# Experts: the gather of the third unit ahead in front of each scatter, in place of the second ahead

### Which function is being tuned?

```python
def _L0_ffn_ref(x, Ws, bs, W1, b1, W2, b2):       # 8192 tokens, D=128, E=8 experts, F=512
    k = int(CAPACITY_FACTOR * N / E)              # 1024 tokens of each expert
    route_prob = jax.nn.softmax(xf @ Ws + bs, axis=-1).T
    route_vals, routes = jax.lax.top_k(route_prob, k)
    xin = xf[routes]
    h = jax.nn.gelu(jnp.einsum('ekd,edf->ekf', xin, W1) + b1[:, None, :])
    out = jnp.einsum('ekf,efd->ekd', h, W2) + b2[:, None, :]
    out = out * route_vals[..., None]
    final = jnp.zeros((N, D), dtype=x.dtype).at[routes.reshape(-1)].add(out.reshape(-1, D))
...
x = x + 0.5 * _L0_ffn_ref(_layernorm(x), ...)
x = x + _L0_attn_ref(_layernorm(x), ...)
x = x + 0.5 * _L0_ffn_ref(_layernorm(x), ...)
```

### What was edited?

In front of scatter u GpSimd's queue holds gather u+3 in place of gather u+2, and three gathers, in place of two, stand ahead of the loop. The last three scatters, in place of two, have no gather in front of them. The ring stays at four buffers, and all the waits stay as they are written.

```diff
 RING = 4
-AHEAD = 2
+AHEAD = 3
...
             def _(pool):
                 for u in range(AHEAD):
                     gather(pool, u)
                 for u in range(UNITS):
                     if u + AHEAD < UNITS:
                         gather(pool, u + AHEAD)
                     scatter(pool, u)
```

### What does the profiler show before the change?

How to read it: one execution, slowest core, us unless ns; L and a number is a source line. 1 busy time by engine, 2 the same in 40 slices (tenths; PEclk the granted TensorE clock), 3 DMA queues, 4 the chain that set the end, 5 groups by cost and what they waited for, 6 DMA issues and landing times. The chain is left out here.

```text
span 1294.9 us, 24781 instructions
## 1 busy us (share of the span) xinstructions
PE 938.2 (72%) x10256; PEld 704.4 (54%) x10256; DVE 705.1 (54%) x1555; ACT 511.9 (40%) x741; POOL 427.5 (33%) x295
## 2 busy tenths in 40 slices
PE   4833797778705289788988998888783439797864
PEld 3833565555503266666675757565653436575643
DVE  6466623331147877967896779655344673432210
ACT  1232132222228486657665756443422412222221
POOL 0000578888721201020102010200000006788885
PEclk9999998889857599999998899989885557988987
DMA  7360233333350111040212111212002012433342
GB/s 202 104 138 1 63 57 65 71 57 63 36 122 1 33 30 29 13 98 19 49 37 66 35 36 35 66 35 50 19 12 47 1 37 41 74 59 63 56 63 26
DMA packets 106445, 68.21 MB, mean 53 GB/s; under 512 B 26145, under 2 KB 101025, under 8 KB 106273
## 3 DMA queue, kind: packets, MB, share of 16 engines
q1 hardware_dynamic: 59072, 44.63, 13.1%
q0 software_dynamic: 22528, 17.32, 10.5%
q10 hardware_dynamic: 24736, 4.72, 2.0%
HBM read 36.62 MB, written 25.69 MB: 48 GB/s over the span
## 5 line engine op out<-in xcount | busy, mean ns | idle before, releaser
L544 POOL DMA_INDIRECT f_e_rows<-normed,f_e_idx x128 | 142.9, 1116 | 183.4 <-DVE f_e_idx L508 145.0
L586 ACT ACTIVATE f_e_hid<-f_e_psH,f_e_we 128x512 f32<-128x512 f32 x128 | 88.0, 687 | 226.9 <-PE f_e_psH L618 224.6
L516 DVE TENSOR_TENSOR f_e_res<-f_e_psO,f_e_we 128x512 f32<-128x512 f32 x32 | 22.1, 692 | 262.4 <-PE f_e_psO L628 262.4
L628 PE MATMUL f_e_psO<-f_e_we,f_e_hid 128*128 128x128 f32 x1024 | 137.8, 300 | 5.4 <-ACT f_e_hid L586 5.3
L618 PE MATMUL f_e_psH<-f_e_rowsT,f_e_we 128*128 128x512 f32 x256 | 138.9, 676 | 1.4 <-ACT f_e_rowsT L579 1.3
L628 PEld LDWEIGHTS f_e_psO<-f_e_we,f_e_hid 128*128 128x128 f32 x1024 | 134.4, 215 | 9.9 <-ACT f_e_hid L586 9.9
L557 POOL DMA_INDIRECT out<-f_e_res,f_e_idx x64 | 104.7, 1635 | 27.8 <-issue 19.0
L557 POOL DMA_INDIRECT x<-f_e_res,f_e_idx x64 | 103.9, 1623 | 27.4 <-issue 18.3
L618 PEld LDWEIGHTS f_e_psH<-f_e_rowsT,f_e_we 128*128 128x128 f32 x256 | 49.2, 212 | 67.9 <-ACT f_e_hid L586 42.5
L597 PE MATMUL f_e_psL<-f_e_ids,f_e_hot 128*128 128x16 bf16 x1024 | 66.7, 207 | 20.2 <-DVE f_e_hot L501 20.2
L1817 POOL TENSOR_TENSOR m_xin<-m_xin,m_h 128x1024 f32<-128x1024 f32 x8 | 19.4, 2425 | 181.5 <-DVE m_inc L1040 181.5
(11 more groups left out here) (316 smaller groups left out, 1908.8 us busy)
## 6 DMA issues: line engine op xcount, KB each, us to landing
f_e_we<-in_expert_w SPq DMA_DIRECT2D x16, 578.0 KB, 3.9
f_r_xs<-in_x SPq DMA_DIRECT2D x8, 512.0 KB, 6.3
normed<-f_r_xn ACTq DMA_DIRECT2D x8, 512.0 KB, 4.4
m_a<-x SPq DMA_DIRECT2D x8, 512.0 KB, 4.8
m_xin<-x SPq DMA_DIRECT2D x8, 512.0 KB, 5.2
m_Y<-m_YP SPq DMA_DIRECT2D x16, 256.0 KB, 3.7
m_X<-m_XP SPq DMA_DIRECT2D x64, 64.0 KB, 2.5
out<-m_xin SPq DMA_DIRECT2D x8, 512.0 KB, 3.2
```

The source lines that it names most:

```text
L516: dve.tensor_tensor(res[k][:], psO[u % 2][:].rearrange("p (c d) -> p c d", d=P), bc(we[e % 2][:, B2_AT:EXPERT_ROW], 1, [P, UCOLS, P]), ALU ...
L544: pool.indirect_dma_start(rows[k][:, n, :], None, normed[:, :], bass.IndirectOffsetOnAxis(idx[:, e, at:at + 1], 0)).then_inc(gathered[k], 16)
L586: act.activation(hid[k][:, f, :], psH[f % 2][:], ACT.Gelu_apprx_tanh, bias=we[e % 2][:, B1_AT + f:B1_AT + f + 1]).then_inc(hid_ready, 1)
L628: last = pe.matmul(psO[u % 2][:, n * P:(n + 1) * P], hid[u % 2][:, f, n * P:(n + 1) * P], we[e % 2][:, W2_AT + f * P:W2_AT + (f + 1) * P], ...
```

### How fast was the old version?

| | |
|---|---|
| time, median of 3 | 1297.78 us (1296.9 to 1298.51) |
| profiled execution | 1297.05 us, span 1294.9 us |
| busy: PE / DVE / ACT / POOL | 938.2 / 705.1 / 511.9 / 427.5 us |
| gathers (L544), 128 | 142.9 us, 1116 ns each |
| scatters (L557), 64 + 64 | 103.9 + 104.7 us, 1623 and 1635 ns each |
| the first expert stage on POOL | 137.35 us to 361.56 us |
| the second expert stage on POOL | 1066.26 us to 1287.11 us |

### What was expected?

GpSimd's own queue, issuing 16 gathers and 16 scatters, was taken to set each expert stage's time. Saving one gather per stage, 2 x 5.1 = 10.2 us plus a few tenths, gave 1287.2 us, between 1282 and 1291.5.

### Did it help?

Faster: a run takes 1.0% less time than it did.

The kernel with the change takes 1286.4 us (median of 4, 1285.11 to 1287.12) against 1298.14 us beside it: a ratio of 0.99, 95% interval 0.9873 to 0.9927. In a second comparison the ratio was 0.9901 (0.9874 to 0.9928). One execution of the kernel before in that comparison took 4241.28 us and is left out, as the ratios go by fast executions alone. The profiled execution has a span of 1283.0 us, 11.9 us under that of before.

What follows compares the result with a forecast made beforehand.

Steps and rivals of the forecast that it cites:

- its sum: Both expert stages: 2 x 5.1 = 10.2 us saved, with a few tenths from the last scatter.
- The main cause: Start of each expert stage: a gather fills GpSimd's idle time awaiting VectorE's result; about 5.1 us off each stage.
- the second gap: GpSimd's idle time before each stage's second scatter, 1.33 and 1.57 us; unit 4's gather was to run ahead of that scatter.
- the 0.30 us step: GpSimd's queue from the second scatter on: indirect transfers follow each other with only this step between them.
- the waits for earlier scatters to land: GpSimd's queue in the expert stages: these waits were forecast to stay; no size given.
- A few tenths from the last scatter: End of the expert stages: a few tenths of a us saved on top of 10.2 us.
- The way to the other side: Gathers beside VectorE's comparisons stretch them: 12 x 2 x 0.8 = 19 us lost, about 1307 us; slower had chance 0.04.

### Why was the prediction right, and where its sum was off?

The time was forecast as 1287.2 us, from one gather (about 5.1 us) saved in each of two expert stages; measured were 1286.4 us and 11.7 us of gain. The two stages gave 9.1 us of it in one profiled execution and 10.2 us in another. The rest has no term in the forecast, so that the total came within 1 us of it is in part luck.

**The main cause is as forecast: GpSimd's idle time while the first results of a stage are awaited is filled with a gather that it must issue anyway.** The wait ahead of the first scatter fell from 4.45 to 0.62 us and from 4.60 to 0.30 us, and the stages became 4.98 and 4.15 us shorter, 5.61 and 4.58 us in a second profiled execution. GpSimd's issuing time in both stages stayed, 351.5 us before and 351.9 us after. With the longer lead in front of the first three scatters alone, the stages became 8.31 us shorter; with it in front of all but the first two, 1.43 us. The gain lies at the start of the stage, and not in a better supply of TensorE through all the units.

**That the second gap must be fed too** was part of the forecast (the gather of unit 4 ahead of the second scatter). With the lead in front of the first scatter alone, the idle time only moved: 6.00 and 5.81 us ahead of the second scatter, stages 4.82 us longer, a ratio of 1.0006 (0.9979 to 1.0033).

**Where the sum was off.** The prediction let the second scatter of the first stage start at 174.33 us as before, with its wait of 1.33 us gone. It started at 175.64 us and still waited 1.34 us, for its result came 1.3 us later: TensorE began the first transposes at 147.18 instead of 146.60 us and its first multiplies up took 6.04 instead of 5.37 us. Timeline of PE, before and then after:

```profile
146.60 1.12 PE L607 MATMUL f_e_psT<-c_ident,f_e_rows 128*128 128x128 f32 x4 [2.88 <-DMA f_e_rows<-normed,f_e_idx]
148.39 5.37 PE L618 MATMUL f_e_psH<-f_e_rowsT,f_e_we 128*128 128x512 f32 x8 [0.68 <-ACT f_e_rowsT L579]
```

```profile
147.18 1.12 PE L607 MATMUL f_e_psT<-c_ident,f_e_rows 128*128 128x128 f32 x4 [3.37 <-DMA f_e_rows<-normed,f_e_idx]
148.97 6.04 PE L618 MATMUL f_e_psH<-f_e_rowsT,f_e_we 128*128 128x512 f32 x8 [0.68 <-ACT f_e_rowsT L579]
```

That is no price of the change: with the change in the second stage alone, and so the first stage left as it was, the second scatter started at 175.15 us, 38.22 us behind the first gather as with the whole change (38.21 us, and 36.98 us before), and the wait ahead of the first was 5.60 instead of 4.45 us. The forecast had taken the times of one execution for fixed. In the second stage the second scatter stood where it was forecast (36.08 us behind the first gather, 36.17 us before), but issuing took 1.3 us longer (175.2 us after 173.9 us), and 4.15 us of gain were left. The forecast also has GpSimd run with only the 0.30 us step from the second scatter on, and counts the waits for earlier scatters to land apart, as staying: one long one near the end of each stage did stay (2.65 and 2.68 us before, 2.75 and 2.69 us after). A few tenths from the last scatter were right: its waits of 0.71 and 0.70 us became 0.30 us.

**The way to the other side did not come.** More gathers might have fallen beside VectorE's comparisons, where they stretch (1.78 us against 1.02 us); 19 us were feared. Gathers took 73.7 and 69.2 us in the stages before, 72.0 and 71.3 us after. The 2.1 us more in the second stage are no price of the change either: with the change in that stage alone its gathers took 68.8 us.

**What stays open.** The stretch between the two stages, which the prediction left out, was shorter too: 701.77 and 702.09 us with the whole change, 704.70 us before. In the five kernels with parts of the change it took 704.12 to 710.60 us, 707.52 us in the one where nothing ahead of it was changed. So variation alone can make the difference of 2.9 us. The median time of the kernels with parts of the change also came out up to 2.9 us worse (the longer lead in front of two scatters) and 3.4 us better (in front of one) than their stages, and single executions of the kernel before went from 1291.97 to 1305.19 us in one comparison. But the whole change was low in both executions, and whether it favours that stretch was not settled.

In the trace the difference arises late in it: GpSimd's instructions stand within 0.2 us of each other up to some 160 us behind the end of the first stage; at 540 us the kernel with the change is 2.5 us behind, and it gains 5.4 us in the mixer's last turn. That turn can be short without the change: it took 67.70 us before and 62.30 us after, 64.29 us in the second execution of the whole change, and 64.02 us with the change in the second stage alone, where nothing ahead of it was changed. The windows from 545 to 620 us behind the end of the first stage show TensorE at a higher granted clock after the change, 0.91 against 0.86 (means of the window). That does not settle it: the clock there was 0.88 in the second execution of the whole change, and 0.92 with the change in the second stage alone, whose stretch was the longer one, 707.52 us. Before, after, the whole change again, and the second stage alone (us, then busy time of PE, PEld, DVE, ACT, POOL, then granted clock, DMA share and GB/s):

```profile
906.60:981.60 75.00, 56.47 (x884) 42.23 (x884) 31.93 (x83) 24.64 (x29) 2.35 (x1) 0.86 0.08 23
```

```profile
901.70:976.70 75.00, 55.56 (x906) 41.75 (x905) 33.14 (x84) 26.50 (x30) 2.35 (x1) 0.91 0.13 37
```

```profile
900.70:975.70 75.00, 55.64 (x892) 42.52 (x892) 32.21 (x84) 26.09 (x30) 2.35 (x1) 0.88 0.11 31
```

```profile
905.90:980.90 75.00, 59.43 (x935) 45.97 (x933) 31.99 (x80) 25.30 (x28) 4.70 (x2) 0.92 0.13 37
```

### What carries over to other kernels?

Here, in an in-order queue that was otherwise full, one more step of lookahead was worth the idle time ahead of the first dependent steps and little more. In another such queue, look for those two or three waits in the engine's timeline, and check that the item moved up has its inputs by then. An item moved into the first gap has to be followed by another for the next: here the idle time otherwise only moved on. A large fall in another engine's wait need not be a gain: with the longer lead from the third scatter on, TensorE's wait for rows in the second stage fell from 32.1 to 23.6 us, and the stage took 220.85 us as before.

### What did the runs show of the hardware that was not expected?

A scatter's row ends well before its data are in memory: with the longer lead in front of the first two scatters alone, the third followed the second without a gather between, and waited 2.51 and 2.63 us for the first two to land. That took back part of the gain. The Trainium skill, in "Perfetto Trace Analysis", section "DMA Instruction — SWDGE (GPSIMD)", says that such a row ends when the last descriptor is generated and not when the data have moved; the trace agrees, with those 2.51 and 2.63 us.

The mixer, with the same code in all the runs, took with the choice of tokens between 701.77 and 710.60 us. An effect of 5 us per stage is seen at once in the stage's own timeline and only with many runs in the whole time: the kernel with the longer lead in front of the first two scatters had 6.96 us less in its stages, and a ratio of 0.9964, which is 4.7 us.
